# The first norm of an attention layer moved into the last group of the recurrent layer before it, and mix terms put ahead of a norm

**Trace summary.** One profiled execution on the slowest core, in us unless ns is written; L12 is line 12 of the kernel. 1 busy time (PEld: TensorE's weight loads), 2 busy tenths in 40 slices (PEclk: granted clock), 3 DMA queues, 4 the chain that ended last, 5 costly groups with the idle time before them and its releaser, 6 DMA issues.

```text
span 3046.6 us, 53530 instructions
## 1 busy us (share of the span) xinstructions
PE 2794.7 (92%) x18016; PEld 2172.7 (71%) x18016; DVE 2018.4 (66%) x4920; ACT 1340.0 (44%) x3438; POOL 665.8 (22%) x436
## 2 busy tenths in 40 slices
PE   7999999878999999589999999999997889999986
PEld 7555555766888888485445554899996768888866
DVE  2778787668999999554555555411101799999992
ACT  1888888533444443353444444323220234444432
POOL 0011110034444445200000000000000444444440
PEclk9999999988999999889999999999997999999998
DMA  2101000323332333200000000300002333333340
GB/s 108 37 24 35 24 34 13 131 77 93 93 93 87 92 87 96 80 28 20 21 20 29 19 19 10 153 1 1 0 0 90 104 93 91 91 88 90 92 125 11
DMA packets 96168, 182.86 MB, mean 60 GB/s; under 512 B 10122, under 2 KB 87498, under 8 KB 92462
## 3 DMA queue, kind: packets, MB, share of 16 engines
q1 hardware_dynamic: 96046, 181.27, 19.2%
HBM read 171.34 MB, written 9.90 MB: 59 GB/s over the span
## 4 chain that ended last, share of the span: by engine, by line
PE 67%; DVE 13%; issue 10%; ACT 8%; POOL 1%; DMA 1%; DVEq 0%; SPq 0%; ACTq 0%; POOLq 0%
PE psum L519 20%; PE psum L314 10%; PE psum L1964 6%; PE psum L1851 4%; PE psum L1337 3%; DVE psum L726 3%; PE psum L510 3%; ACT arena L1617 3%; ACT arena L2231 2%; PE psum L1864 2%; PE psum L1906 2%; PE psum L526 2%; PE psum L1349 2%; DVE arena L741 2%; PE psum L533 2%
## 5 line engine op out<-in xcount | busy, mean ns | idle before, releaser
L519 PE MATMUL psum<-arena 128*128 128x200 f32 x4096 | 774.4, 348 | 51.2 <-DVE arena L902 18.6
L519 PEld LDWEIGHTS psum<-arena 128*128 128x128 f32 x4096 | 724.1, 198 | 135.7 <-issue 79.9
L1140 POOL TENSOR_TENSOR arena<-arena 128x800 f32<-128x800 f32 x256 | 454.9, 1780 | 453.8 <-DVE psum L726 453.8
L741 DVE TENSOR_TENSOR_SCAN arena<-arena,psum 128x808 f32<-128x808 f32 x256 | 469.9, 1835 | 37.2 <-PE psum L510 22.0
L314 PE MATMUL psum<-arena 128*128 128x200 f32 (+1 forms) x1920 | 332.4, 335 | 15.1 <-POOLq L139 13.4
L314 PEld LDWEIGHTS psum<-arena 128*128 128x128 f32 x1920 | 328.4, 192 | 16.9 <-POOLq L139 13.3
L1617 ACT ACTIVATE arena<-arena 100x361 f32<-100x361 f32 x512 | 300.4, 590 | 87.2 <-DVE arena L1545 85.5
L1120 POOL TENSOR_TENSOR arena<-arena 128x800 f32<-128x800 f32 x80 | 141.3, 1767 | 775.3 <-DVE arena L749 600.2
L726 DVE TENSOR_TENSOR psum<-arena 128x808 f32<-128x808 f32 x256 | 280.3, 1095 | 6.6 <-DVE arena L741 1.7
L1545 DVE CUSTOM_DVE_ANT_0 arena<-psum,arena 100x361 f32<-100x361 f32 x512 | 254.0, 530 | 45.5 <-ACT arena L1617 37.9
L1337 PEld LDWEIGHTS psum<-arena 100*128 100x128 f32 x1536 | 146.3, 142 | 131.1 <-ACT arena L1629 60.3
(11 more groups left out here) (142 smaller groups left out, 3855.1 us busy)
## 6 DMA issues: line engine op xcount, KB each, us to landing
arena<-v_rows SPq DMA_DIRECT2D x512, 202.0 KB, 3.2
arena<-ctxT SPq DMA_DIRECT2D x32, 722.0 KB, 4.3
arena<-L_w SPq DMA_DIRECT2D x9, 1024.0 KB, 10.1
arena<-L_w SPq DMA_DIRECT2D x8, 1152.0 KB, 16.0
v_rows<-arena SPq DMA_DIRECT2D x32, 202.0 KB, 2.1
arena<-L_fc SPq DMA_DIRECT2D x4, 1024.0 KB, 8.0
arena<-L_pj SPq DMA_DIRECT2D x4, 1024.0 KB, 15.8
arena<-xT SPq DMA_DIRECT2D x4, 800.0 KB, 12.2
```

Source lines behind the costliest of these rows:

```text
L519: mm = pe.matmul(chunk(bank, j), m.W[n][:, k, c * P:(c + 1) * P], src[:, k, :], start=k == 0, stop=k == C - 1)
L741: dve.tensor_tensor_scan(m.ring[n % 4].rearrange("p j e -> p (j e)"), m.we[:, cc].rearrange("p j e -> p (j e)"), m.kv, 0.0, ALU.mult, ALU. ...
L1140: pool.tensor_tensor(sv, sv, rb, ALU.mult).then_inc(sem("r_states"), 1)
```

**Old kernel.**

| | before |
|---|---|
| time, median of three | 3045.12 us (3043.93 to 3047.5) |
| the profiled execution | 3048.42 us |
| its span in the profile | 3046.6 us |
| TensorE busy | 2794.7 us (92%) |
| VectorE busy | 2018.4 us (66%) |
| ScalarE busy | 1340.0 us (44%) |
| GpSimd busy | 665.8 us (22%) |
| mean granted TensorE clock | 0.961 |

**Task.**

```python
# L0, its end
x = out @ Wo + bo + hidden_state
x = (x - mean(x)) * rsqrt(var(x) + 1e-6) * gamma + beta
# L1 and L3
xa  = ln(x, ln1_w, ln1_b)
sx  = shift(xa) - xa                       # one token back, the first from the state
xxx = tanh((xa + sx * maa_x) @ maa_w1)     # five parts of 32
xm  = xa + sx * (maa_stack + xxx @ maa_w2) # five mixes: k, decay, v, r, g
# r, k, v, g and the decay from these; a scan over the tokens; a norm of each head
x1  = x + (og * g) @ Wo.T
xc  = ln(x1, ln2_w, ln2_b)
x   = x1 + sigmoid(xr2 @ Wfr.T) * (relu(xk2 @ Wfk.T)**2 @ Wfv.T)
# L2, its start
q = ln(x, ln1_w, ln1_b) @ q_w + q_b
```

**Modification.** At the end of L1, the norm of L2's first pair (`lead`) is put in pieces between the operations of the last group's back stage. Its buffers lie over the spread and ring buffers of the scan, and its sums are in banks 0 and 1. In the hand-over from L0, parts of the last pair's norm move behind mix terms of the first group, its affine moves behind the decay's tanh, and that affine reads a copy of its two vectors. The norm class and `act_squares`, `act_rstd` are not changed.

```diff
 # the recurrent layer
+    def ahead(n, eng, k, rec, back):
+        if back and not rec and me.next_lead:
+            me.next_lead[n](eng, k)
 # ... tensor
                 heads(core.gmean_w, m.osq, "head_var")
+                ahead(0, pe, "means", rec, back)
...
                 mix(0)
-                rest(0, pe, "variances 3", front, rec)
             if back:
                 project_half("o", m.og2, 1, 3, "out_sum")
+                ahead(0, pe, "variances", rec, back)
             if front:
                 wait(pe, "mix_term", f, 4)
                 mix(1)
...
+                rest(0, pe, "bank 2 read", front, rec)
                 project_half("k", m.xm[0], 0, 2, "k_sum")
+                rest(0, pe, "variances 3", front, rec)
                 wait(pe, "mix_term", f, 8)
                 mix(2)
 # ... vector (after group_done, head_normed, gated, state0_in_xs2, ffn_mix)
+                ahead(1, dve, "fold 0", rec, back)
+                ahead(1, dve, "centre", rec, back)
+                ahead(1, dve, "squares", rec, back)
+                ahead(1, dve, "scale", rec, back)
+                ahead(1, dve, "fold 1", rec, back)
...
-                rest(1, dve, "centre 3", front, rec)
+                rest(1, dve, "scale 2", front, rec)
             step(6)
...
                 mix_term(0)
-                rest(1, dve, "squares 3", front, rec)
+                rest(1, dve, "centre 3", front, rec)
...
                 mix_term(1)
-                rest(1, dve, "scale 3", front, rec)
+                rest(1, dve, "squares 3", front, rec)
             step(10)
...
                 mix_term(2)
+                rest(1, dve, "scale 3", front, rec)
             step(11)
...
+                mix_term(3)
                 if not rec and after.tail:
                     dve.wait_ge(*after.done)
                     columns()
-                mix_term(3)
 # ... scalar (after head_affine, before n2's square, after xc)
+                ahead(2, act, "squares", rec, back)
+                ahead(2, act, "rstd", rec, back)
                 m.n2.act_square(act, b)
+                ahead(2, act, "affine", rec, back)
...
                 act.activation(m.thl[0:DD, :], chunk(3, 0, 0, DD), ACT.Tanh).then_inc(sem("decay_hidden"), 1)
+                rest(2, act, "affine 3", front, rec)
 # L0: the tail's pieces
-                               bias=vec_("beta", c), scale=vec_("gamma", c)).then_inc(norm_ready.sem, 1)
+                               bias=norm_vec[:, 1, c:c + 1], scale=norm_vec[:, 0, c:c + 1]).then_inc(norm_ready.sem, 1)
...
+        if k == "bank 2 read":
+            pe.wait_ge(norms[1].cen.sem, norms[1].cen.at(z, 2))
...
-        if k == "centre 3":
+        if k == "scale 2":
             dve_residual(dve, z, 1)
             dve_scale(dve, p)
             dve_fold(dve, z)
+        if k == "centre 3":
             dve_centre(dve, z)
...
             act_affine(act, p)
             act_squares(act, z)
             act_rstd(act, z)
+        if k == "affine 3":
             act_affine(act, z)
 # L2: memory, start and the new pieces
+    r3 = Region(core.arena, core.lead_at)
+    norms = [FoldedNorm(core, told, u, 0, 2 * u, 2 * u + 1).memory(r3).signals(folds) for u in range(2)]
+    first = [FoldedNorm(core, told, u, 0, 0, 1).signals(folds) for u in range(2)]
...
-        means(0)
-        variances(0)
         queries_and_next(0, True)
...
-        fold(0, 0)
-        norm_ahead(0, True)
-        norm_scaled(0)
-        fold(1, 1)
         with dve.Fori(0, pairs - 2) as t:
...
-        norm_ahead(0, True)
         with act.Fori(1, pairs) as t:
...
+    def pe_lead(pe, k):
+        for u in range(2):
+            if k == "means":
+                first[u].pe_mean(pe, 0)
+            if k == "variances":
+                first[u].pe_var(pe, 0)
+    def dve_lead(dve, k):
+        if k == "centre":
+            dve.wait_ge(first[1].mu.sem, first[1].mu.at(0, 2))
+        for u in range(2):
+            if k == "fold 0":
+                first[u].dve_fold(dve, group(u), 0)
+            if k == "centre":
+                first[u].dve_center(dve, group(u), 0)
+            if k == "squares":
+                first[u].dve_fold_squares(dve, 0)
+            if k == "scale":
+                first[u].scale(dve, 0)
+            if k == "fold 1":
+                norms[u].dve_fold(dve, group(u, 1), 1)
+    def act_lead(act, k):
+        if k == "rstd":
+            act.wait_ge(first[1].var.sem, first[1].var.at(0, 2))
+        for u in range(2):
+            if k == "squares":
+                first[u].act_square(act, 0)
+            if k == "rstd":
+                first[u].act_log(act, 0)
+        if k == "rstd":
+            for u in range(2):
+                first[u].act_exp(act, 0)
+        if k == "affine":
+            act.wait_ge(weights.sem, weights.at(1))
+            act_affine(act, 0, True)
```

More of the change, by code:

```diff
@@ L85, in __init__ @@
         self.own = r.at
+        self.lead_at = 0
         self.psum = ctx.enter_context(nc.psum_tensor("psum", [P, 8, 512], F32))
@@ L151, with __init__ @@
 class Layer:
-    def __init__(self, sync, tensor, vector, scalar, gpsimd, done, early, left, pieces, tail=None):
+    def __init__(self, sync, tensor, vector, scalar, gpsimd, done, early, left, pieces, tail=None, lead=None):
         self.sync, self.tensor, self.vector, self.scalar, self.gpsimd = sync, tensor, vector, scalar, gpsimd
         self.done, self.early, self.left, self.pieces, self.tail = done, early, left, pieces, tail
+        self.lead, self.next_lead = lead, None
 def two(v):
@@ L175, in program @@
                 stack.append(rwkv(core, shared, f"L{n}", 0 if n == 1 else G, after))
+            if after:
+                after.next_lead = stack[-1].lead
             after = stack[-1]
@@ L375, in __init__ @@
         self.we = r.take(2, 4, NB * E)
+        core.lead_at = r.at
         self.spread = [r.take(2, 4, E) for _ in range(4)]
@@ L1142, in gpsimd @@
         turns(pool, body)
-    return Layer(sync, tensor, vector, scalar, gpsimd, (sem("group_done"), m.s["group_done"].at(base + G)),
+    me = Layer(sync, tensor, vector, scalar, gpsimd, (sem("group_done"), m.s["group_done"].at(base + G)),
                  (sem("gate_sum"), m.s["gate_sum"].at(base + G)), m.left_early,
                  (G, lambda g: (sem("group_done"), m.s["group_done"].at(g + base, 1))))
+    return me
 def gqa_attention(core, name, after):
@@ L1184, in gqa_attention @@
     norms = [FoldedNorm(core, told, u, 1, 2 * u, 2 * u + 1).memory(r).signals(folds) for u in range(2)]
+    norm_vec = r.take(2, C)
     s2 = [n.s2.rearrange("p c n -> p (c n)") for n in norms]
@@ L1585, in vector @@
         turns(dve, step)
+        dve.tensor_copy(norm_vec, vec[:, VN.index("gamma"):VN.index("beta") + 1])
         for u in range(2):
@@ L1715, in mha_attention @@
     folds = s("folds", 8)
-    norms = [FoldedNorm(core, told, u, 0, 2 * u, 2 * u + 1).memory(r).signals(folds) for u in range(2)]
     over = r.at
@@ L1720, in mha_attention @@
     nmask = [r.take(S) for _ in range(2)]
+    pr = [r.take(3 * P) for _ in range(8)]
     vs = [r.take(3, D) for _ in range(2)]
     qs = [r.take(C, L) for _ in range(2)]
-    pr = [r.take(3 * P) for _ in range(8)]
     pT = [r.take(3, 4, L) for _ in range(2)]
@@ L1726, in mha_attention @@
     masks = r.take(B * S // 4).bitcast(MASK)
+    r3 = Region(core.arena, core.lead_at)
+    assert r.at <= r3.at
+    norms = [FoldedNorm(core, told, u, 0, 2 * u, 2 * u + 1).memory(r3).signals(folds) for u in range(2)]
     r2 = Region(core.arena, over)
@@ L1729, in mha_attention @@
     pj = r2.take(F // P, D)
-    hid = [r2.take(F // P, N) for _ in range(2)]
+    assert r2.at <= core.lead_at
+    hid = [r3.take(F // P, N) for _ in range(2)]
     left = start + 3 * C * D
     behind = G // 2
+    first = [FoldedNorm(core, told, u, 0, 0, 1).signals(folds) for u in range(2)]
+    for u in range(2):
+        first[u].yc, first[u].s2, first[u].rs = norms[u].yc, norms[u].s2, norms[u].rs
+        first[u].mean_ps, first[u].var_ps = (core.bank[b][:, u * N:(u + 1) * N] for b in (0, 1))
     yq = [v.rearrange("p a b -> p (a b)")[:, 0:C * N].rearrange("p (c n) -> p c n", c=C) for v in vs]
@@ L2015, in fold, with norm_ahead @@
                 norms[u].dve_fold(dve, xo(t, u), i)
-        def norm_ahead(t, first):
+        def norm_ahead(t):
             for u in range(2):
-                if not first:
-                    dve.wait_ge(q_normed.sem, q_normed.at(t, 4 * u - 4))
+                dve.wait_ge(q_normed.sem, q_normed.at(t, 4 * u - 4))
                 norms[u].dve_center(dve, xo(t, u), t)
@@ L2035, in queries_and_next @@
         def queries_and_next(t, more):
-            norm_ahead(t + 1, False)
+            norm_ahead(t + 1)
             queries(t, 0)
@@ L2191, in norm_ahead @@
                 norms[u].act_exp(act, t)
[L2192 to L2198, removed]
-        norm_ahead(0, True)
+            act_affine(act, t, False)
         with act.Fori(1, pairs) as t:
```

(24 more changed lines are left out.)

**Outcome.** Faster: a run takes 0.66% less time than it did.

The change makes the kernel faster: 3027.65 us median of four runs (3022.91 to 3034.8) against 3045.49 us, ratio 0.9934 with a 95% interval of 0.992 to 0.9949. That is 17.8 us less, between 15.5 and 24.4 us by the interval.

What follows compares the result with a forecast made beforehand. At two layer handovers, TensorE was taken as bound by a serial norm and the first mix term as waiting behind two centres and the affine; 3045.1 - 12 - 8 = 3025 us, range 3017 to 3033.

Steps and rivals of the forecast that it cites:

- 12 us for the norm: Recurrent layer to 16-head layer: about 13.0 us of TensorE waiting on a serial norm go, 1 us taken back, net 12.
- 8 us for the order of the mix terms: First layer to recurrent layer: the value eviction moves from 639.69 to about 631 to 632 us, 8 us.
- only the second pair's mean stays: Start of the 16-head layer: the query product needs only that mean ahead of it, under 1 us; about 13.0 go.
- The cost in the last group: Last recurrent group: folds, centres and variances fit idle engine time; logarithms and exponentials end late, costing 1 us.
- 1 us was taken back: Last recurrent group: logarithms and exponentials, about 4 us, start at 1281.3, end near 1285.3; the square began at 1284.31.
- The first mix term: Handover from the first layer: put ahead of the norm's two centres, it starts 3.8 us earlier than 617.64.
- The strongest way to the other side: In-order waits put the norm on the last group's path, some 13 us; moved affine adds 3: 3048 us; slower 0.03.

**Why the prediction was right, and where it was off.**

**The main cause** is that TensorE no longer waits for a norm at the start of the 16-head layer. Between the last write of the recurrent layer and the first query product there were 13.96 us before and 0.84 us after. With the moved norm alone the kernel took 3032.29 us, 0.49% less than before, of the 0.66% that the whole change brings. With the norm moved and also done again at the old place, the wait was 14.10 us again and the gain was gone (3051.9 us, ratio 1.0012). The rest of the gain is the order of the mix terms in the handover from the first layer: alone it took 3040.19 us against 3047.66 us (ratio 0.9976).

**The time.** 3025 us was predicted, 3027.65 was measured, inside the range of 3017 to 3033. The sum was two gains, 12 us for the norm and 8 us for the order of the mix terms. Tried alone, they brought about 15 us (10.7 to 19.5 by the interval) and 7.5 us (4.9 to 10.1); together 17.8 us (15.5 to 24.4).

**The wait at the start of the 16-head layer.** The forecast that only the second pair's mean stays, and that 13.0 us go, held: 13.12 us went (13.96 - 0.84). The norm was a chain of small steps on three engines at a place where nothing else was left to do, so its length was time.

**The cost in the last group** held in size, and its reason was half right. 1 us was taken back for the moved pieces, on the ground that the Ln and Exp with their table loads start only after the variances and end about 1 us later than the second norm's square began. From the second norm's mean to the MLP's first product it took 13.01 us before, 14.05 us with the whole change, and 13.85 to 13.88 us in the three other executions traced with the moved norm. The pair of functions took 3.98 us (1279.96 to 1283.94), as assumed, but started 0.38 us after the write of x1 began, not 0.8: the variances were issued 0.2 us ahead of that write. The square then came 3.23 us after the second norm's mean began (1280.62 to 1283.85) instead of 2.75 (1281.56 to 1284.31): half a microsecond. The other half is a term that the forecast did not have: TensorE waited 2.51 us for the square instead of 2.05, and the second norm's eight variance products then took 2.19 us instead of 1.62.

The length of the whole group does not show this cost. With the norm alone the group grew by 0.34 us, as the MLP's products took 18.96 us instead of 19.43. In the trace of the whole change it was even 1.26 us shorter, which is no saving of the change: eight head-norm products took 1.62 us there instead of 2.97, at the higher clock, as they did with the order of the mix terms alone, where the group is unchanged and took 51.42 us instead of 53.74.

Each of these norms shows two table loads of 1.28 us, one ahead of Ln and one ahead of Exp. The Trainium skill, page "ScalarE: Activation LUTs", section "What ACT_TABLE_LOAD costs", states about 1283 ns for a load and about 1380 ns of drain on top of it. The trace agrees on the load and shows no drain: Ln ended at 1281.99 us, the load ran from 1282.02 to 1283.30, and Exp began at 1283.31. The Trainium skill, page "ScalarE: Activation LUTs", section "Table sets: the hidden batching unit", says that Ln followed by Exp needs one load, as one set has both. Here the measurement decides: there are two.

**The handover from the first layer.** The predicted 8 us, from the value eviction at 631 to 632 us instead of 639.69, held when this order was tried alone: the stretch from the recurrent layer's first mean to its first scan product fell from 58.24 to 50.73 us, and the kernel took about 7.5 us less. The first mix term, forecast to start 3.8 us earlier, came 25.00 us after that mean instead of 28.85. In the profiled execution of the whole change the term was off: 5.13 us (58.24 to 53.11). Two of its projections took 5.67 and 4.66 us, where the same order alone showed 4.61 and 2.98; the granted clock of the stretch was 0.87 against 0.90. The affine's new place carries part of this gain: with the affine alone put back ahead of the eviction of the keys, the value projection started 3.3 us after its mix was ready (627.98 to 631.28) and not at once.

One duration in this handover is longer than that of the same operations by themselves, before the change as after it. The last pair's scale (two operations) and the GpSimd add beside it took 3.42 and 2.41 us where they overlapped (630.52 and 630.68 us; 3.43 and 2.41 us before), and the value projection waits for that add. Two scales of the same shape took 1.90 us where GpSimd was idle (at 1324.42), and an add took 1.74 us where VectorE did next to nothing (at 635.36). The Trainium skill, page "SBUF — State Buffer", section "SBUF: two separate sides", states that a VectorE operation with two operands in this memory and a GpSimd operation that reads it hold a shared port in turn. The trace agrees with that; no run here takes the two apart to show it.

**The rest.** Of the 13.6 us between the two profiled spans, the change's own stretches give 19.5 (5.13 + 1.26 + 13.12), and the first query products behind the removed wait 0.8 more. Lost are 3.44 us up to the end of the first layer, 2.39 in the body of the recurrent layer and 0.87 behind the start of the 16-head layer, where the change leaves the operations as they were. In the first two the granted clock was lower than before (0.96 against 1.00, 0.94 against 0.96). The order alone shows neither (granted clock 1.00 and 0.96 there), the norm alone only the first (0.96), and the kernel that does the norm twice, with the same first layer, was granted 1.00 there again. The four times of the changed kernel spread by 12 us, the 23 of the kernel before by 11. The two parts alone multiply to 0.9951 x 0.9976 = 0.9927, inside the interval of the whole, so no loss between them has to be explained.

**The strongest way to the other side** was that in-order waits put the whole norm on the last group's chain, some 13 us, and that the moved affine holds the value eviction where it was, 3 us more. Neither happened. The group's chain lost about 1 us: nearly every piece stood behind an operation whose engine then waited longer than the piece takes. The moved affine ended at 635.87 us, and the value eviction began at 637.84, when its projection released it.

**What to carry to other kernels.**

A serial norm at the start of a layer costs its full length when every engine waits for it; look for a stage before it whose own chain leaves each engine idle, and place each piece behind the operation after which that engine waits longest. Bound such a move by the wait it removes (here 13.1 us), then check, piece by piece, whether it ends before its engine is next needed. In a handover, put what the next stage waits for ahead of the last of the old stage, and read the gain from the operation that starts the next transfers, over more than one execution.

**What the runs showed of the hardware that was not expected.**

Executions differ in where the granted TensorE clock is low, also where the code is the same, and that hides gains of this size in a single trace. The end of the first layer is the same in the kernel before and in the one with the norm alone; it was granted 1.00 in one execution and 0.96 in the other, and its end came 2.93 us later in the second (591.72 against 588.79). A higher clock also went with the removed wait: from the recurrent layer's end to the second pair's query product the granted clock was 0.75 before and 1.00 after, and the first 32 query products took 5.58 us instead of 6.37.

A small delay came with a second cost. In all four traces with the moved norm, TensorE waited 2.51 us instead of 2.05 for the second norm's square, and the eight variance products behind that wait took 2.00 to 2.19 us instead of 1.62. From that norm's mean to the MLP's first product the granted clock was 0.68 or 0.69, against 0.84 before and 0.85 with the order of the mix terms alone.
